# Gated convolution block: both rows of a front in one tanh, one scaling and one gate over two PSUM banks; the norm sums in the convolution's bank; the first tap written to PSUM; five x loads before the loop

## The chip, the cores and the metric

The program runs on the 8 NeuronCores of one Trainium2 chip. Every core does the same work on its own data, and nothing is exchanged between them. The metric is the device time of the slowest core in microseconds (us).

## The reference

x has 4 images of 128 channels, 128 rows and 512 columns, all in float32. Per pixel: an RMS norm over the channels, a projection to 512 channels, a gate, a depthwise 3x3 convolution, a silu, a projection back to 128 channels, and the residual.

```python
y = _rmsnorm2d(x, g_norm)                            # x * rsqrt(mean over channels of x^2 + eps) * g
ab = jnp.einsum('oc,bcft->boft', w_in, y) + b_in[None, :, None, None]
a, b = (ab[:, :H], ab[:, H:])                        # H = 256
y = a * jax.nn.sigmoid(b)
y = conv_general_dilated(y, w_dw, (1, 1), [(1, 1), (2, 0)], feature_group_count=H) + b_dw
y = jax.nn.silu(y)
out = jnp.einsum('co,boft->bcft', w_out, y) + b_out[None, :, None, None]
return x + out
```

## The kernel before

Each core holds one image's half: 64 output rows and the rows they need, as 33 fronts (m) of two rows (front 0 has one) that give 32 pairs of output rows. Channels are the 128 partitions, and a row is 512 elements long. H = 256 is two halves (h) of 128 channels. Half 0 is convolved by TensorE (PE): its gated rows y0 are moved by DMA (move_y) into yb, whose partitions are 4 row phases of 32 channels, and four groups g of 12 matmuls (conv, into the PSUM bank p_blk) do the taps. Half 1 is convolved by VectorE (DVE): nine taps over 1024 elements, the first of them a scaled copy on ScalarE (ACT), first_tap, and eight as (y1 * weight) + sum, tap(m, 0) to tap(m, 7), with the sum in the two PSUM banks p_tap. first_tap writes the SBUF tile z1, tap 0 reads z1 and writes p_tap, and tap 7 reads p_tap and writes z1.

Matmuls of the input projection and of conv run in three passes of split values (a high part and a low rest), so ACT makes the high parts (xn_high, block_high) and GpSimd (POOL) the rests (xn_low, block_low), besides the normalisation (normalise) and the power -0.5 of the mean squares (inverse_rms).

All five engines have a list written out by hand, and every dependence is a semaphore wait on constants. After a hand-made head for fronts 0 and 1, every engine runs one loop over steps s. In step s the projection of front s runs beside the convolution of pair s-2 and the output projection of pair s-3:

- PE: four times project_in(s, i) (3 matmuls into a b bank, 3 into an a bank, for one row of one half) and conv(s-2, g), with project_out(s-3, 0) behind the third conv and project_out(s-3, 1) behind the fourth, then sum_squares(s+3) into p_norm.
- ACT: silu_taps(s-3) first; then four times sigmoid(s, i) (a tanh of the b bank into sig and a second instruction, 0.5 * sig + 0.5) with silu_block(s-2, g) between, and xn_high, square, block_high, and first_tap(s-1) at the end.
- DVE: add_residual(s-4, 1), mean_squares(s+2), then the eight taps of pair s-2 with four gate(s, i) and add_residual(s-3, 0) among them. gate is (a + bias) * sig.
- SP issues all DMA from one queue: gather_ms, store, load(s+4) of x, move_y row by row, send_rinv, spread_rinv (the inverse norm, sent to DRAM and read back spread over the partitions), move_z.

PSUM has eight banks of 128x512 f32: p_norm, p_b, two p_a, p_o, p_blk and two of p_tap. The b bank alternates with p_o only in the head.

## Time and profile before

| | us |
|---|---|
| median of 3 runs (lowest to highest) | 564.87 (564.2 to 564.92) |
| the profiled execution's own time | 563.79 |
| its span on the slowest core | 562.0 |
| spans of the 8 cores | 557.0 to 562.0 |
| PE, DVE, ACT, POOL busy | 514.3, 510.9, 405.4, 282.3 |

The span runs from the first to the last instruction, and the launch around it is the 1.8 us that the own time is longer. Busy times are sums over the instructions. Those of PE are of pipelined matmuls whose ends are modelled, so that a matmul's recorded time reaches beyond the start of the next; how fast PE goes is read from the starts. On ACT and DVE too, an instruction that waits for nothing starts about 0.1 us before the recorded end of the one ahead of it.

### The profile page before, as it was taken

To read this page: it belongs to the slowest core of one execution; us is meant where nothing else is said; L and a number is where in the kernel's file an instruction comes from. 1 tells how busy PE (TensorE), PEld (TensorE's weight loads), DVE (VectorE), ACT (ScalarE), POOL (GpSimd) and SP (SyncE) were. 2 spreads that over 40 slices of the span, in tenths; PEclk is the share of its full clock that TensorE was granted. 3 is DMA by queue.
4 is the path that set the end of the run, shared out by engine and by line. 5 is a ranking of instruction groups with operands and counts; after the bars stand their busy time and mean duration, and the time that the engine had idled before them with its cause. 6 is when DMAs were issued, how large, how long until landed. Compare 5 with 4: busy or idle time off the path is not lost.

```text
span 562.0 us, 8624 instructions; the slowest of 8 cores (557.0 to 562.0 us)
## 1 busy us (share of the span) xinstructions
PE 514.3 (92%) x2836; PEld 387.9 (69%) x2836; DVE 510.9 (91%) x552; ACT 405.4 (72%) x563; POOL 282.3 (50%) x140
## 2 busy tenths in 40 slices
...
GB/s 161 95 150 37 99 129 170 173 154 182 151 168 171 187 178 160 180 171 180 153 172 158 164 179 186 154 187 174 176 172 161 149 177 168 145 136 127 113 75 112
DMA packets 62576, 86.20 MB, mean 153 GB/s; under 512 B 15940, under 2 KB 49348, under 8 KB 62532
## 3 DMA queue, kind: packets, MB, share of 16 engines
...
## 4 chain that ended last, share of the span: by engine, by line
DVE 62%; issue 24%; PE 5%; POOL 5%; DMA 2%; ACT 2%; SPq 1%; DVEq 0%; POOLq 0%
DVE p_tap L579 38%; DVE y L564 14%; DVE z L579 6%; DVE xr L592 3%; PE p_blk L689 1%; POOL yb_lo L344 1%; DMA xr<-x 1%; POOL xn L329 1%; POOL block_lo L350 1%; POOL rinv L321 1%; SPq L269 1%; PE p_o L706 1%; DMA ms_sb<-ms_row 1%; ACT sig L400 1%; PE p_o L708 1%
## 5 line engine op out<-in xcount | busy, mean ns | idle before, releaser
L579 DVE SCALAR_TENSOR_TENSOR p_tap<-y,wdw,p_tap 128x1024 f32<-128x1024 f32 (+1 forms) x200 | 247.2, 1239 | 2.4
L344 POOL TENSOR_TENSOR yb_lo<-yb,yb_hi 128x1024 fp32r<-128x1024 f32 x33 | 72.2, 2187 | 212.0 <-ACT yb_hi L411 212.0
L689 PE MATMUL p_blk<-yb_hi,block_lo 128*128 128x256 f32 x500 | 141.7, 283 | 10.3 <-POOL yb_lo L344 10.3
L689 PE MATMUL p_blk<-yb_hi,block_hi 128*128 128x256 f32 x500 | 141.5, 283 | 0.0
L689 PE MATMUL p_blk<-yb_lo,block_hi 128*128 128x256 f32 x500 | 141.4, 283 | 0.0
L564 DVE SCALAR_TENSOR_TENSOR y<-p_a,bin_sb,sig 128x512 f32<-128x512 f32 x130 | 96.9, 746 | 23.4 <-ACT sig L403 20.7
L400 ACT ACTIVATE sig<-p_b,bin_half 128x512 f32<-128x512 f32 x125 | 85.5, 684 | 40.8 <-PE p_b L645 40.8
L689 PEld LDWEIGHTS p_blk<-yb_hi,block_lo 128*128 128x128 f32 x500 | 95.0, 190 | 17.4 <-issue 8.7
L689 PEld LDWEIGHTS p_blk<-yb_hi,block_hi 128*128 128x128 f32 x500 | 95.1, 190 | 5.3
L403 ACT ACTIVATE sig<-sig,half 128x512 f32<-128x512 f32 x130 | 94.2, 725 | 4.2
L689 PEld LDWEIGHTS p_blk<-yb_lo,block_hi 128*128 128x128 f32 x500 | 95.3, 191 | 0.0
L423 ACT ACTIVATE zb<-p_blk,bblk 128x256 f32<-128x256 f32 x125 | 58.6, 469 | 35.3 <-PE p_blk L689 27.3
L645 PE MATMUL p_b<-xn_hi,win_lo 128*128 128x512 f32 x125 | 66.6, 533 | 18.5 <-ACT sig L400 11.0
L579 DVE SCALAR_TENSOR_TENSOR p_tap<-y,wdw,z 128x1024 f32<-128x1024 f32 (+1 forms) x40 | 81.1, 2045 | 0.0
L321 POOL TENSOR_TENSOR rinv<-ms_sb,neg_half 128x8 f32<-128x8 f32 x33 | 58.3, 1768 | 35.9 <-DMA ms_sb<-ms_row 35.9
L329 POOL TENSOR_TENSOR xn<-xr,rinv_b 128x1024 f32<-128x1024 f32 x30 | 73.3, 2444 | 0.1
L336 POOL TENSOR_TENSOR xn_lo<-xn,xn_hi 128x1024 fp32r<-128x1024 f32 x30 | 72.1, 2404 | 2.2 <-ACT xn_hi L389 2.2
L706 PE MATMUL p_o<-s,wout 128*128 128x512 f32 x124 | 64.9, 605 | 3.6 <-ACT s L445 3.4
L708 PE MATMUL p_o<-z,wout 128*128 128x512 f32 x124 | 64.2, 600 | 0.0
L445 ACT ACTIVATE s<-z,bdw_sb 128x1024 f32<-128x1024 f32 x32 | 39.7, 1240 | 26.0 <-DVE z L579 26.0
L645 PE MATMUL p_a<-xn_hi,win_lo 128*128 128x512 f32 x130 | 52.5, 404 | 0.6 <-DVE y L564 0.6
L645 PE MATMUL p_a<-xn_hi,win_hi 128*128 128x512 f32 x130 | 52.0, 400 | 0.0
...
## 6 DMA issues: line engine op xcount, KB each, us to landing
...
z<-zb SPq DMA_DIRECT2D x128, 128.0 KB, 2.7
...
ms_sb<-ms_row SPq DMA_DIRECT2D x33, 4.0 KB
rinv_dram<-rinv SPq DMA_DIRECT2D x33, 4.0 KB, 4.5
```

Of the source, the lines that this page charges most:

```text
L321: nc.gpsimd.tensor_tensor(rinv[:, m % 2, :], ms_sb[:, m % 2, :], neg_half[:, :], ALU.pow).then_inc(rinv_ready, 1)
L329: nc.gpsimd.tensor_tensor(xn[:, :], front(m), rinv_b[:, m % 2, :], ALU.mult).then_inc(xn_ready, 1)
L336: nc.gpsimd.tensor_tensor(xn_lo[:, m % 2, :], xn[:, :], xn_hi[:, m % 2, :].bitcast(fp32), ALU.subtract).then_inc(xn_lo_ready, 1)
L344: nc.gpsimd.tensor_tensor(yb_lo[:, s, :, 1:1 + TB], yb[:, :, :], yb_hi[:, s, :, 1:1 + TB].bitcast(fp32), ALU.subtract).then_inc(yb_lo_read ...
L400: nc.scalar.activation(s, b_bank(n)[:, :], ACT.Tanh, bias=bin_half[:, HB + h:HB + h + 1], scale=0.5).then_inc(tanh_ready, 1)
L403: nc.scalar.activation(s, s, ACT.Identity, bias=half[:, 0:1], scale=0.5).then_inc(sig_ready, 1)
L564: nc.vector.scalar_tensor_tensor(out=y, in0=a, scalar=bin_sb[:, h:h + 1], in1=s, op0=ALU.add, op1=ALU.mult).then_inc(y_ready, 1)
L579: last = nc.vector.scalar_tensor_tensor(out=after[:, r:r + n, :], in0=y1[:, at:at + n, kw:kw + T], scalar=wdw[:, kh * KW + kw:kh * KW + kw ...
L645: ins = nc.tensor.matmul(psum, w, v, start=i == 0, stop=i == len(todo) - 1)
L689: last = nc.tensor.matmul(conv_bank(n), w[:, g, dp, dj, :], v[:, (m + dp) % BLOCK_SLOTS, g, dj:dj + TB], start=i == 0, stop=i == len(todo) ...
L706: nc.tensor.matmul(bank, wout[:, 1, :], s1[:, m % 2, r, :, :], start=True, stop=False)
L708: nc.tensor.matmul(bank, wout[:, 0, :], z0[:, m % 2, PH * r:PH * (r + 1), :], start=False, stop=True).then_inc(p_o_ready, 1)
```

## The change

- One instruction for both rows: project_b(s, h) writes both rows of one half into the two banks of a new p_b[128, 2, 512], project_a(s, h) into the two of p_a; tanh(s, h) and half_up(s, h) are one ACT instruction of 1024 elements each, and gate0(s) one on DVE. gate1(s) stays one for each row. There are now two b/a exchanges a step in the place of four, each pair of banks having no second one beside it. b of half 1 waits for the tanh of half 0, a of half 1 for gate0, and a of half 0 of the next front for gate1.
- p_norm is half of the bank p_blk: sum_squares(s+3) waits for the last silu_block of its step, and conv(s-2, 0) waits for mean_squares(s+2).
- first_tap writes p_tap, so tap 0 reads p_tap and not z1. Since there is one p_tap, first_tap(m) waits for tap(m-1, 7).
- The orders of all engines' loops are new. project_out(s-3, 0) stands behind the second conv, silu_taps(s-3) behind half_up(s, 0), and move_y moves both rows' quarters one after another when gate0 is done.
- In the head, load(4) of x is issued behind spread_rinv(1), square(4) comes behind the first sigmoid of front 1, and block_high(0) ahead of the second.

```diff
             load(2)
             gather_ms(0)
+            gather_ms(1)
             load(3)
-            gather_ms(1)
             send_rinv(0)
+            spread_rinv(0)
+            send_rinv(1)
             gather_ms(2)
-            send_rinv(1)
-            spread_rinv(0)
             spread_rinv(1)
+            load(4)
+            gather_ms(3)
             send_rinv(2)
-            gather_ms(3)
             spread_rinv(2)
             send_rinv(3)
-            move_y(0, 0)
-            move_y(0, 1)
+            move_y(0)
             spread_rinv(3)
-            load(4)
             for s in range(1, STEPS):
                 if s + 2 >= FAST:
                     gather_ms(s + 2)
...
                 if s + 2 >= FAST:
                     send_rinv(s + 2)
-                move_y(s, 1)
+                move_y(s)
                 if s + 2 >= FAST:
                     spread_rinv(s + 2)
...
+            def tanh(m, h):
+
+                if not valid(m, FRONTS):
+                    return
+                n, first = unit(m, h), halves_of(m)[0]
                 act.wait_ge(b_ready, n + 1)
-                if n >= SIG_SLOTS:
-                    act.wait_ge(y_ready, n - SIG_SLOTS + 1)
-                nc.scalar.activation(s, b_bank(n)[:, :], ACT.Tanh, bias=bin_half[:, HB + h:HB + h + 1], scale=0.5
-                                     ).then_inc(tanh_ready, 1)
-                act.wait_ge(tanh_ready, n + 1)
+                if h == 0 and m >= 1:
+                    act.wait_ge(y0_ready, m)
+                if h == 1 and m >= 1:
+                    act.wait_ge(y1_ready, rows_to(m - 1))
+                nc.scalar.activation(sig[:, h, first:, :], p_b[:, first:, :], ACT.Tanh,
+                                     bias=bin_half[:, HB + h:HB + h + 1], scale=0.5).then_inc(tanh_ready, 1)
+
+            def half_up(m, h):
+                if not valid(m, FRONTS):
+                    return
+                s = sig[:, h, halves_of(m)[0]:, :]
+                act.wait_ge(tanh_ready, unit(m, h) + 1)
                 nc.scalar.activation(s, s, ACT.Identity, bias=half[:, 0:1], scale=0.5).then_inc(sig_ready, 1)
...
+                act.wait_ge(y1_ready, rows_to(m) + 1)
+                if m >= 1:
+                    act.wait_ge(tap_done, len(TAPS) * m)
                 kh, kw = FIRST
                 for r, at, n in tap_runs(m, kh):
-                    last = nc.scalar.activation(z1[:, m % 2, r:r + n, :], y1[:, at:at + n, kw:kw + T], ACT.Copy,
+                    last = nc.scalar.activation(p_tap[:, r:r + n, :], y1[:, at:at + n, kw:kw + T], ACT.Copy,
...
+            block_high(0)
             sigmoid(1, 1)
             blocks_high(1)
-            block_high(0)
-            sigmoid(1, 2)
             first_tap(0)
             block_high(1)
-            sigmoid(1, 3)
             for s in range(2, STEPS):
+                tanh(s, 0)
+                silu_block(s - 2, 0)
+                half_up(s, 0)
                 silu_taps(s - 3)
-                sigmoid(s, 0)
-                silu_block(s - 2, 0)
+                silu_block(s - 2, 1)
                 xn_high(s + 1)
-                sigmoid(s, 1)
-                silu_block(s - 2, 1)
-                sigmoid(s, 2)
+                square(s + 3)
+                tanh(s, 1)
                 silu_block(s - 2, 2)
-                square(s + 3)
-                sigmoid(s, 3)
+                half_up(s, 1)
                 block_high(s)
                 silu_block(s - 2, 3)
                 first_tap(s - 1)
...
+            def gate0(m):
+
+                if not valid(m, FRONTS):
+                    return
+                first = halves_of(m)[0]
+                dve.wait_ge(a_ready, unit(m, 0) + 1)
+                dve.wait_ge(sig_ready, unit(m, 0) + 1)
+                if m >= 2:
...
+                nc.vector.scalar_tensor_tensor(out=y0[:, m % 2, first:, :, :].rearrange("p r t j -> p (r t j)"),
+                                               in0=p_a[:, first:, :].rearrange("p r t -> p (r t)"),
+                                               scalar=bin_sb[:, 0:1],
+                                               in1=sig[:, 0, first:, :].rearrange("p r t -> p (r t)"),
+                                               op0=ALU.add, op1=ALU.mult).then_inc(y0_ready, 1)
...
+                for r in halves_of(m):
                     y = y1[:, (ROWS * m + r) % Y1_ROWS, PAD:TP].rearrange("p (j t) -> p t j", t=PH)
-                    a, s = (v.rearrange("p (t j) -> p t j", t=PH) for v in (a, s))
-                nc.vector.scalar_tensor_tensor(out=y, in0=a, scalar=bin_sb[:, h:h + 1], in1=s,
-                                               op0=ALU.add, op1=ALU.mult).then_inc(y_ready, 1)
+                    a, s = (v.rearrange("p (t j) -> p t j", t=PH) for v in (p_a[:, r, :], sig[:, 1, r, :]))
+                    nc.vector.scalar_tensor_tensor(out=y, in0=a, scalar=bin_sb[:, 1:2], in1=s,
+                                                   op0=ALU.add, op1=ALU.mult).then_inc(y1_ready, 1)
...
-                z = z1[:, m % 2, :, :]
-                before, after = z if i == 0 else p_tap, z if i == len(TAPS) - 1 else p_tap
+                after = p_tap
+                if i == len(TAPS) - 1:
+                    after = z1[:, m % 2, :, :]
+                    if m >= 2:
+                        dve.wait_ge(z1_ready, m - 1)
                 for r, at, n in tap_runs(m, kh):
                     last = nc.vector.scalar_tensor_tensor(
                         out=after[:, r:r + n, :], in0=y1[:, at:at + n, kw:kw + T],
-                        scalar=wdw[:, kh * KW + kw:kh * KW + kw + 1], in1=before[:, r:r + n, :],
+                        scalar=wdw[:, kh * KW + kw:kh * KW + kw + 1], in1=p_tap[:, r:r + n, :],
                         op0=ALU.mult, op1=ALU.add)
...
                 add_residual(s - 4, 1)
                 if s > 2:
                     mean_squares(s + 2)
                 tap(s - 2, 0)
-                gate(s, 0)
                 tap(s - 2, 1)
                 tap(s - 2, 2)
-                gate(s, 1)
+                gate0(s)
                 tap(s - 2, 3)
-                gate(s, 2)
+                add_residual(s - 3, 0)
                 tap(s - 2, 4)
                 tap(s - 2, 5)
-                add_residual(s - 3, 0)
                 tap(s - 2, 6)
-                gate(s, 3)
+                gate1(s)
                 tap(s - 2, 7)
...
+                if m >= FAST + 1:
+                    pe.wait_ge(zb_ready, G * (m - FAST))
...
+            def project_b(m, h):
+                if not valid(m, FRONTS):
+                    return
+                if unit(m, h) >= 1:
+                    pe.wait_ge(tanh_ready, unit(m, h))
+                project(m, h, p_b, HB + h, b_ready)
+
+            def project_a(m, h):
+                if not valid(m, FRONTS):
+                    return
+                if h == 1:
+                    pe.wait_ge(y0_ready, m + 1)
+                elif m >= 1:
+                    pe.wait_ge(y1_ready, rows_to(m - 1))
+                project(m, h, p_a, h, a_ready)
...
+                if g == 0:
+                    pe.wait_ge(ms_read, min(m + FAST + 1, FRONTS))
...
             for s in range(2, STEPS):
-                project_in(s, 0)
+                project_b(s, 0)
                 conv(s - 2, 0)
-                project_in(s, 1)
+                project_a(s, 0)
                 conv(s - 2, 1)
-                project_in(s, 2)
+                project_out(s - 3, 0)
+                project_b(s, 1)
                 conv(s - 2, 2)
-                project_out(s - 3, 0)
-                project_in(s, 3)
+                project_a(s, 1)
                 conv(s - 2, 3)
                 project_out(s - 3, 1)
                 sum_squares(s + 3)
```

On ACT, a step of the loop before begins with the silu of the taps (`s<-z`). `sig<-p_b` is tanh, `sig<-sig` the scaling, `zb<-p_blk` silu_block, `xn_hi<-xn` xn_high and `xsq<-xr` square.

```order
L445 ACTIVATE s<-z,bdw_sb 128x1024
L400 ACTIVATE sig<-p_b,bin_half 128x512
L403 ACTIVATE sig<-sig,half 128x512
L423 ACTIVATE zb<-p_blk,bblk 128x256
L389 ACTIVATE xn_hi<-xn 128x1024
L400 ACTIVATE sig<-p_b,bin_half 128x512
L403 ACTIVATE sig<-sig,half 128x512
L423 ACTIVATE zb<-p_blk,bblk 128x256
L400 ACTIVATE sig<-p_b,bin_half 128x512
L403 ACTIVATE sig<-sig,half 128x512
L423 ACTIVATE zb<-p_blk,bblk 128x256
L380 ACTIVATE xsq<-xr 128x1024
```

The same stretch of the changed kernel, from the tanh that begins a step:

```order
L382 ACTIVATE sig<-p_b,bin_half 128x1024
L414 ACTIVATE zb<-p_blk,bblk 128x256
L390 ACTIVATE sig<-sig,half 128x1024
L436 ACTIVATE s<-z,bdw_sb 128x1024
L414 ACTIVATE zb<-p_blk,bblk 128x256
L370 ACTIVATE xn_hi<-xn 128x1024
L361 ACTIVATE xsq<-xr 128x1024
L382 ACTIVATE sig<-p_b,bin_half 128x1024
L414 ACTIVATE zb<-p_blk,bblk 128x256
L390 ACTIVATE sig<-sig,half 128x1024
L402 ACTIVATE yb_hi<-yb 128x4x256
L414 ACTIVATE zb<-p_blk,bblk 128x256
```

The silu of the taps has moved from the head of the step to the fourth place, behind a tanh, a silu_block and a scaling, and tanh and scaling are half as many with twice the elements.

On DVE, before, from add_residual(s-4, 1) at the head of a step (`y<-p_a` is a gate, `p_tap<-y,wdw` a tap, `xr<-p_o` a residual):

```order
L592 SCALAR_TENSOR_TENSOR xr<-p_o,bout_sb,xr 128x512
L546 TENSOR_SCALAR ms_row<-p_norm 128x256
L579 SCALAR_TENSOR_TENSOR p_tap<-y,wdw,z 128x1024
L564 SCALAR_TENSOR_TENSOR y<-p_a,bin_sb,sig 128x512
L579 SCALAR_TENSOR_TENSOR p_tap<-y,wdw,p_tap 128x1024 x2
L564 SCALAR_TENSOR_TENSOR y<-p_a,bin_sb,sig 128x512
L579 SCALAR_TENSOR_TENSOR p_tap<-y,wdw,p_tap 128x1024
L564 SCALAR_TENSOR_TENSOR y<-p_a,bin_sb,sig 128x2x256
L579 SCALAR_TENSOR_TENSOR p_tap<-y,wdw,p_tap 128x1024 x2
L592 SCALAR_TENSOR_TENSOR xr<-p_o,bout_sb,xr 128x512
```

The changed kernel, from tap 0 of a step to the residual that begins the next:

```order
L580 SCALAR_TENSOR_TENSOR p_tap<-y,wdw,p_tap 128x1024 x3
L547 SCALAR_TENSOR_TENSOR y<-p_a,bin_sb,sig 128x1024
L580 SCALAR_TENSOR_TENSOR p_tap<-y,wdw,p_tap 128x1024
L593 SCALAR_TENSOR_TENSOR xr<-p_o,bout_sb,xr 128x512
L580 SCALAR_TENSOR_TENSOR p_tap<-y,wdw,p_tap 128x1024 x3
L562 SCALAR_TENSOR_TENSOR y<-p_a,bin_sb,sig 128x2x256 x2
L580 SCALAR_TENSOR_TENSOR z<-y,wdw,p_tap 128x1024
L593 SCALAR_TENSOR_TENSOR xr<-p_o,bout_sb,xr 128x512
```

Three taps stand together ahead of gate0, the residual has moved ahead of taps 4 to 6, and tap 0 has the form of the others.

On SP's queue in the head, before, from send_rinv(0) (`xr<-x` is a load of x, `ms_sb<-ms_row` gather_ms, `rinv_b<-rinv_dram` spread_rinv, `yb<-y` move_y):

```order
L219 DMA rinv_dram<-rinv 128x8
L209 DMA ms_sb<-ms_row 128x1x8
L219 DMA rinv_dram<-rinv 128x8
L229 DMA rinv_b<-rinv_dram 128x512
L229 DMA rinv_b<-rinv_dram 128x1024
L219 DMA rinv_dram<-rinv 128x8
L209 DMA ms_sb<-ms_row 128x1x8
L229 DMA rinv_b<-rinv_dram 128x1024
L219 DMA rinv_dram<-rinv 128x8
L245 DMA yb<-y 32x4x256 x4
L229 DMA rinv_b<-rinv_dram 128x1024
L200 DMA xr<-x 128x1024 x2
```

The changed kernel, from gather_ms(0) and gather_ms(1):

```order
L194 DMA ms_sb<-ms_row 128x1x8 x2
L185 DMA xr<-x 128x1024
L204 DMA rinv_dram<-rinv 128x8
L214 DMA rinv_b<-rinv_dram 128x512
L204 DMA rinv_dram<-rinv 128x8
L194 DMA ms_sb<-ms_row 128x1x8
L214 DMA rinv_b<-rinv_dram 128x1024
L185 DMA xr<-x 128x1024
L194 DMA ms_sb<-ms_row 128x1x8
L204 DMA rinv_dram<-rinv 128x8
L214 DMA rinv_b<-rinv_dram 128x1024
L204 DMA rinv_dram<-rinv 128x8
```

The load of front 4 (before, the first of the two in the last row) now stands ahead of gather_ms(3), where before move_y(0) and spread_rinv(3) were ahead of it; the load of front 3 stands behind gather_ms(1).

## Rows read from the trace of the kernel before

**Rows 1.** The page's part 1: engine, busy us (share), xinstructions

```profile
PE 514.3 (92%) x2836; PEld 387.9 (69%) x2836; DVE 510.9 (91%) x552; ACT 405.4 (72%) x563; POOL 282.3 (50%) x140
```

**Rows 2.** One stretch of 100 us: busy PE, PEld, DVE, ACT, POOL; PEclk, DMA, GB/s

```profile
200.00:300.00 100.00, 100.00 (x577) 77.50 (x577) 99.54 (x100) 80.14 (x113) 58.38 (x27) 1.00 0.67 174
```

**Rows 3.** Timeline of PE over one step, then its last row 13 steps on

```profile
260.31 0.50 PE L645 MATMUL p_b<-xn_hi,win_lo 128*128 128x512 f32 x1
...
263.23 0.40 PE L645 MATMUL p_b<-xn_hi,win_lo 128*128 128x512 f32 x1
...
264.63 0.28 PE L689 MATMUL p_blk<-yb_hi,block_lo 128*128 128x256 f32 x1
...
266.08 0.39 PE L645 MATMUL p_b<-xn_hi,win_lo 128*128 128x512 f32 x1
...
268.91 1.02 PE L706 MATMUL p_o<-s,wout 128*128 128x512 f32 x2
...
275.23 0.64 PE L656 MATMUL p_norm<-xsq,ones 128*32 128x256 f32 x8
...
476.69 0.64 PE L656 MATMUL p_norm<-xsq,ones 128*32 128x256 f32 x8
```

**Rows 4.** Who waited for whom on PE, 100 to 500 us

```profile
PE p_b L645 <- ACT sig L400: 0.5, 1, 0.5
```

**Rows 5.** Timeline of DVE in the same step, then the first tap at the start

```profile
261.39 2.77 DVE L579 SCALAR_TENSOR_TENSOR p_tap<-y,wdw,z 128x1024 f32<-128x1024 f32 x1
...
264.73 2.60 DVE L579 SCALAR_TENSOR_TENSOR p_tap<-y,wdw,p_tap 128x1024 f32<-128x1024 f32 x2
...
58.97 1.28 DVE L579 SCALAR_TENSOR_TENSOR p_tap<-y,wdw,z 128x1024 f32<-128x1024 f32 x1
```

**Rows 6.** Timeline of POOL in the same step

```profile
260.65 2.41 POOL L329 TENSOR_TENSOR xn<-xr,rinv_b 128x1024 f32<-128x1024 f32 x1
```

**Rows 7.** Timeline of ACT in the same step

```profile
269.11 0.47 ACT L423 ACTIVATE zb<-p_blk,bblk 128x256 f32<-128x256 f32 x1 [0.69 <-PE p_blk L689]
...
269.48 1.05 ACT L380 ACTIVATE xsq<-xr 128x1024 f32<-128x1024 f32 x1
...
276.08 1.25 ACT L445 ACTIVATE s<-z,bdw_sb 128x1024 f32<-128x1024 f32 x1 [0.76 <-DVE z L579]
```

**Rows 8.** ACT groups of one shape over the run

```profile
L403 ACT ACTIVATE sig<-sig,half 128x512 f32<-128x512 f32 x130 | 94.2, 725 | 4.2
...
L400 ACT ACTIVATE sig<-p_b,bin_half 128x512 f32<-128x512 f32 x125 | 85.5, 684 | 40.8 <-PE p_b L645 40.8
...
L389 ACT ACTIVATE xn_hi<-xn 128x1024 fp32r<-128x1024 f32 x32 | 33.6, 1051 | 2.5 <-DVE xn L531 1.5 <-POOL xn L329 1.0
...
L389 ACT ACTIVATE xn_hi<-xn 128x512 fp32r<-128x512 f32 x1 | 0.6, 630 | 6.5 <-DVE xn L531 6.5
```

**Rows 9.** Timeline of ACT in the first 60 us

```profile
30.24 1.06 ACT L389 ACTIVATE xn_hi<-xn 128x1024 fp32r<-128x1024 f32 x1 [1.48 <-DVE xn L531]
...
39.78 1.06 ACT L380 ACTIVATE xsq<-xr 128x1024 f32<-128x1024 f32 x1 [8.48 <-DMA xr<-x]
...
46.44 1.04 ACT L411 ACTIVATE yb_hi<-yb 128x1024 fp32r<-128x1024 f32 x1
...
55.48 1.06 ACT L411 ACTIVATE yb_hi<-yb 128x1024 fp32r<-128x1024 f32 x1 [4.63 <-DMA yb<-y]
```

**Rows 10.** The DMA-issuing queue of SP in the first 60 us

```profile
15.70 1.39 SPq L229 DMA_DIRECT2D rinv_b<-rinv_dram  x2
...
31.95 0.93 SPq L200 DMA_DIRECT2D xr<-x  x2
...
49.82 2.46 SPq L245 DMA_DIRECT2D yb<-y  x4
```

**Rows 11.** POOL, then PE, before the first convolution

```profile
56.61 2.17 POOL L344 TENSOR_TENSOR yb_lo<-yb,yb_hi 128x1024 fp32r<-128x1024 f32 x1 [2.25 <-ACT yb_hi L411]
...
58.93 0.55 PE L689 MATMUL p_blk<-yb_hi,block_lo 128*128 128x256 f32 x1 [8.26 <-POOL yb_lo L344]
```

More of the change, by code:

```diff
@@ L12 @@
 G = 128 // Q
[L13 removed]
+X_SLOTS, Y1_SLOTS, BLOCK_SLOTS = 9, 4, 3
 FAST = 4
@@ L42, in halves_of, with unit, rows_to @@
         return [r for r in range(ROWS) if ROWS * m - 1 + r >= 0]
-    def units_to(m):
-        return sum(HB * len(halves_of(i)) for i in range(m))
-    def unit(m, r, h):
-        return units_to(m) + h * len(halves_of(m)) + halves_of(m).index(r)
-    def unit_of(m, i):
-        if not valid(m, FRONTS) or i >= HB * len(halves_of(m)):
-            return None
-        h, at = divmod(i, len(halves_of(m)))
-        return units_to(m) + i, halves_of(m)[at], h
-    UNITS = units_to(FRONTS)
+    def unit(m, h):
+        return HB * m + h
+    UNITS = HB * FRONTS
+    def rows_to(m):
+        return ROWS * m + 1
     def first_token(m):
         return PT - len(halves_of(m)) * T
-    FILL = units_to(3)
-    def b_bank(n):
-        return p_o if n < FILL and n % 2 else p_b
-    def tanh_before(n):
-        return n - 1 if n <= FILL else n
     LAST_CONV = G * (PAIRS - 1)
     def conv_bank(n):
-        return (p_blk, p_a[0], p_a[1], p_b)[n - LAST_CONV if n > LAST_CONV else 0][:, 0:TB]
+        return (p_blk[:, :], p_a[:, 0, :], p_a[:, 1, :], p_b[:, 0, :])[n - LAST_CONV if n > LAST_CONV else 0][:, 0:TB]
     TWO_OUT = ROWS * (PAIRS - 2)
     def out_bank(n):
-        return p_norm if n > TWO_OUT and n % 2 else p_o
+        return p_b[:, 1, :] if n > TWO_OUT and n % 2 else p_o[:, :]
     def tap_runs(m, kh):
```

125 lines of the change are left out of this document (51 added, 74 removed).

## The prediction, made before the changed kernel was run

> **What bounds the kernel now.** I began with the busy shares: PE and DVE are near level over the run [rows 1], and in the middle both read full, 100.00 and 99.54 of 100 us [rows 2]. Busy time cannot tell which of the two sets the pace, so I went to the timelines. On PE the starts stand close through the whole step: from the first p_b at 260.31 to the end of the first conv at 263.23, six projection matmuls in 1.40 (263.23 to 264.63), twelve conv matmuls in 1.45 (264.63 to 266.08), and so on to the norm sums at 275.23 [rows 3]. Thirteen steps later the same row is at 476.69, so a step is 201.46 / 13 = 15.50. The list of waits has a single one for PE between 100 and 500 us, 0.5 us long [rows 4]. PE has nothing to wait for and 15.5 us of work: **it is the bound of the loop**.
>
> DVE looks as full, but not by its own work. Tap 0 takes 2.77 against 1.28 for the same instruction at 58.97, before POOL is in its loop, and two other taps take 2.60 together [rows 5]. POOL normalises from 260.65 to 263.06 [rows 6], and tap 0, which reads two SBUF tiles, ends 1.1 behind that, at 264.16. It is held off by POOL. DVE's own demand is 15.5 - 1.4 = about 14.1.
>
> The first 60 us are another regime. PE stands idle 8.26 before the first conv at 58.93 [rows 11]. ACT stands 8.48 at square(4), whose x is loaded by the issue at 31.95 [rows 9, 10], and behind it wait both sigmoids of front 1 and all that follows.
>
> **Part by part.** I count a step from its first p_b = 0; conv 0 ends at 2.92.
>
> *Tap 0 from PSUM.* 2.77 becomes 1.28. On DVE that is 1.4, on the path nothing, since PE is the bound. The new wait is first_tap(m) on tap(m-1, 7): it can no longer run beside the taps. Behind it on ACT stands tanh of the next step, which needs b at 1.4 anyway, and DVE's tap 0 waits for it: a copy of 1.05 [rows 8] and two hand-overs, 1.2, of which add_residual and mean_squares cover about 1.0. DVE comes to some 14.2 of 15.5. The cover is 1.3; if it were gone, DVE would be the bound.
>
> *Merged instructions.* A copy on ACT costs 0.630 for 512 and 1.051 for 1024 elements, so 512 more cost 0.42 [rows 8]. tanh: 0.684 + 0.42 = 1.10. Scaling: 0.725 + 0.42 = 1.15. That frees 4 x 0.684 + 4 x 0.725 - 2 x 2.25 = 1.1 us of ACT a step, which is worth nothing by itself. On PE the 24 projection, 48 conv, 4 output and 4 norm matmuls of a step are the same as before, and so is the number of changes between them.
>
> *The new order.* PE: b0 to 1.4, conv 0 to 2.92, a0 (1.40), conv 1 (1.45), project_out(s-3, 0) at 5.77, where it needs silu_taps. On ACT silu_taps stands behind silu_block(s-2, 0), which needs conv 0. A silu_block starts 0.20 behind the start of PE's next matmul (269.11 against 268.91), and 0.37 later the next instruction can start [rows 3, 7]. Then the scaling takes 1.15, of which 0.1 overlaps, silu_taps 1.25 [rows 7], and I take 0.05 for the semaphore: 0.20 + 0.37 + 1.05 + 1.25 + 0.05 = 2.92 behind conv 0. PE wants it after 1.40 + 1.45 = 2.85, less the 0.12 by which weights are loaded ahead (1.45 / 12), so 2.73. **PE waits 0.2 in each step**, where before silu_taps came first and project_out one conv later. From step 4 to the last norm sums there are 26 steps: +5.2. Bounds: if the second 512 elements cost as much as the first (1.45) it is 0.5 a step, +13; if the chain is just short enough, none.
>
> The other new waits I find covered. b1 at 7.5 needs the tanh of b0 (2.8); a1 at 10.3 needs gate0, which starts when the scaling is done (4.7) and ends at 6.0; a0 of the next front at 18.4 needs gate1 (13.7). Between b0 and conv 0 mean_squares has from the norm sums' end, about 0.2, until 1.5. silu_block 3 ends at 13.9, a microsecond ahead of the norm sums. move_y has four DMAs from 6.0 on; in the head four took from 49.82 to 55.44 to land [rows 9, 10], so block_high can start at 12.0 or so, which is when ACT gets to it, and block_low is done near 15.4, where conv 0 of the next step wants it at 17.0. SP has send_rinv ahead of move_y; what is behind it, spread_rinv and move_z, has a microsecond or more left.
>
> The Trainium skill, Perfetto Trace Analysis, Optimizing Tensor Performance (Matmuls), says that independent matmul groups should rotate through different PSUM banks so that the evacuation of one overlaps the next group; this change gives that up for a and b. By that rule alone a step would pay a tanh and a gate, 1.10 + 1.27, or 60 us in 26 steps. In this kernel's order conv and output matmuls of 4.6 or more stand between two uses of either pair, so I price it at nothing.
>
> *The head.* load(4) now stands behind spread_rinv(1), which before was issued by 17.1 [rows 10]: x is there by 25, and ACT's 8.48 are gone. Following the new lists, xn_high(2) starts at 30.8 (30.24 before; DVE has a gate and a build ahead), tanh(1, 0) 31.8, scaling 32.9, square(4) 34.0, block_high(0) 35.0 (46.44 before [rows 9]), block_low(0) 36.1 to 38.3 (2.2 as in [rows 11]). move_y(1) waits for that and goes at 38.3 against 49.82 [rows 10]: 11.5 earlier. It lands 5.6 later at 43.9, block_high(1) to 45.0, block_low(1) to 47.3, conv 0 at 47.4 against 58.93 [rows 11]: 11.5 again. The other additions, load(3) behind gather_ms(1) and the builds of DVE in another order, I cost at nothing: they lie beside the way of the first inverse norms over DRAM, whose last leg is issued only at 15.70 [rows 10]. Bounds: only the 8.48, or 2 us more than 11.5 for what a chain of twelve stations may be misread.
>
> *The tail* is DVE's taps, which no POOL work disturbs before or after: gate0 saves 0.1, first_tap comes later. I take 0 with 1 on either side.
>
> **Sum.** -11.5 + 5.2 = -6.3, on the profiled execution's 563.79 (span 562.0 and 1.8 around it): 557.5. The median of the runs is 1.1 above that execution, so **558.6**.
>
> **Rivals.**
>
> 1. *No wait at project_out.* ACT is a little faster than I add up, the step stays 15.50: -11.5, 553.4. For it: 0.2 is the difference of two sums near 3. Against it: each term has its row. Chance 0.20.
> 2. *The head gives less.* What ended the head was not x but the normalisation chain over DRAM, or load(3) comes too late: -8.5 + 5.2, 561.6. For it: SP's list in the head is serial. Chance 0.13.
> 3. *Slower.* One mechanism, at project_out: a merged ACT instruction gains nothing over two, the scaling takes 1.45, PE waits 0.5 a step, +13.0 - 11.5, **566.4**. It decides from 0.45 a step on. For it: all PE waits of the loop cost in full, there being no slack in PE. Against it: 1.051 against 0.630 [rows 8]. Chance 0.09.
> 4. *DVE was the bound.* Then the 1.4 of tap 0 count in full in every step: 564.9 - 11.5 - 26 x 1.4 = 517. PE's one wait and its even starts speak against it [rows 3, 4]. The Trainium skill, Perfetto Trace Analysis, Identifying the Most-Contended Engine, judges Tensor by its weight loads and not by matmul busy time, and names the engine with the highest occupancy; here that gives DVE (99.54 against 77.50 [rows 2]), and the trace's starts on PE say otherwise. Chance 0.03.
>
> **How the numbers follow.** My forecast has the other 0.55, and within it the range 556 to 561.5 (0.1 to 0.3 a step, 1 for the head and tail). The range of 8 in 10 goes down past rival 1, to 551, and up past rival 2, to 564.5; rivals 3 and 4 and the ends of the others are outside. A measurement of this kernel tells about 0.2%, 1.1 us, from no change. Faster by more: 0.87 (forecast, rivals 1, 2 and 4, less their upper ends); within: 0.05; slower: 0.08.
>
> **What would show it.** In the profile after: the first conv near 47.5; no wait of ACT for x at square(4); norm sums 15.7 apart; about 0.2 us a step of PE (or its weight loads) waiting for the silu of the taps on project_out; tap 0 at 1.28 and DVE with about a microsecond idle a step, ended by p_o and sig; scaling near 1.15. I am wrong if PE waits at another place in each step (p_a for gate0, conv for ms_row or yb_lo), or if the starts on PE are closer than before.

## The result

| | before | after |
|---|---|---|
| median of 4 runs each (lowest to highest), us | 564.89 (564.2 to 565.75) | 557.72 (556.45 to 558.95) |
| ratio (95% interval) | | 0.987 (0.983 to 0.990) |
| the profiled execution, its span | 563.79, 562.0 | 556.51, 554.7 |
| spans of the 8 cores | 557.0 to 562.0 | 552.2 to 554.7 |

The kernel is 7.2 us faster; 558.6 was forecast. Here and below, ratios leave out executions in which one half of the chip ran at a lower clock, so that a median can lie above what its ratio says.

### The profile page after: what moved, and what is told of

It reads as the page before. It is cut to its first block, busy times and chain, and to the rows that moved or that the text cites. A ratio compares the mean times of both kernels' runs of the same rounds, so it can differ in the third digit from the quotient of the medians.

```text
span 554.7 us, 8338 instructions; the slowest of 8 cores (552.2 to 554.7 us)
## 1 busy us (share of the span) xinstructions
PE 515.1 (93%) x2836; PEld 387.4 (70%) x2836; DVE 486.6 (88%) x520; ACT 372.3 (67%) x435; POOL 277.6 (50%) x140
## 4 chain that ended last, share of the span: by engine, by line
PE 85%; DVE 5%; DMA 4%; POOL 2%; issue 2%; ACT 1%; SPq 0%; DVEq 0%; ACTq 0%; POOLq 0%
PE p_blk L699 31%; PE p_b L642 16%; PE p_a L642 15%; PE p_o L714 10%; PE p_o L716 9%; PE p_blk L655 3%; DVE p_tap L580 2%; DVE zb L510 1%; POOL rinv L302 1%; DMA rinv_b<-rinv_dram 1%; DMA ms_sb<-ms_row 1%; DMA rinv_dram<-rinv 1%; DMA yb<-y 1%; DMA xr<-x 1%; DVE y L547 0%
## 5 line engine op out<-in xcount | busy, mean ns | idle before, releaser
L580 DVE SCALAR_TENSOR_TENSOR p_tap<-y,wdw,p_tap 128x1024 f32<-128x1024 f32 (+1 forms) x240 | 290.2, 1215 | 7.3 <-ACT p_tap L425 2.0
L382 ACT ACTIVATE sig<-p_b,bin_half 128x1024 f32<-128x1024 f32 (+1 forms) x66 | 72.8, 1104 | 63.0 <-PE p_b L642 63.0
L699 PEld LDWEIGHTS p_blk<-yb_hi,block_lo 128*128 128x128 f32 x500 | 95.3, 191 | 15.5 <-issue 8.5
L302 POOL TENSOR_TENSOR rinv<-ms_sb,neg_half 128x8 f32<-128x8 f32 x33 | 54.5, 1653 | 46.2 <-DMA ms_sb<-ms_row 46.2
L642 PE MATMUL p_b<-xn_hi,win_lo 128*128 128x512 f32 x130 | 67.9, 522 | 9.3 <-DVE xn_lo L526 5.8
L390 ACT ACTIVATE sig<-sig,half 128x1024 f32<-128x1024 f32 (+1 forms) x66 | 74.5, 1129 | 0.1
L593 DVE SCALAR_TENSOR_TENSOR xr<-p_o,bout_sb,xr 128x512 f32<-128x512 f32 x62 | 46.6, 751 | 27.7 <-PE p_o L716 27.7
L714 PE MATMUL p_o<-s,wout 128*128 128x512 f32 x124 | 66.6, 619 | 3.7 <-ACT s L436 3.7
L425 ACT ACTIVATE p_tap<-y,wdw 128x1024 f32<-128x1024 f32 (+1 forms) x40 | 37.3, 944 | 33.3 <-DVE z L580 33.3
L642 PE MATMUL p_a<-xn_lo,win_hi 128*128 128x512 f32 x130 | 52.1, 401 | 0.0
```

What stands on the lines that cost most here:

```text
L302: nc.gpsimd.tensor_tensor(rinv[:, m % 2, :], ms_sb[:, m % 2, :], neg_half[:, :], ALU.pow).then_inc(rinv_ready, 1)
L382: nc.scalar.activation(sig[:, h, first:, :], p_b[:, first:, :], ACT.Tanh, bias=bin_half[:, HB + h:HB + h + 1], scale=0.5).then_inc(tanh_re ...
L390: nc.scalar.activation(s, s, ACT.Identity, bias=half[:, 0:1], scale=0.5).then_inc(sig_ready, 1)
L580: last = nc.vector.scalar_tensor_tensor(out=after[:, r:r + n, :], in0=y1[:, at:at + n, kw:kw + T], scalar=wdw[:, kh * KW + kw:kh * KW + kw ...
L642: ins = nc.tensor.matmul(psum, w, v, start=i == 0, stop=i == len(todo) - 1)
L699: last = nc.tensor.matmul(conv_bank(n), w[:, g, dp, dj, :], v[:, (m + dp) % BLOCK_SLOTS, g, dj:dj + TB], start=i == 0, stop=i == len(todo) ...
```

## The profile after

The page's part 1, its chain that ended last, and the window that answers to [rows 2]:

```profile
PE 515.1 (93%) x2836; PEld 387.4 (70%) x2836; DVE 486.6 (88%) x520; ACT 372.3 (67%) x435; POOL 277.6 (50%) x140
...
PE 85%; DVE 5%; DMA 4%; POOL 2%; issue 2%; ACT 1%; SPq 0%; DVEq 0%; ACTq 0%; POOLq 0%
...
200.00:300.00 100.00, 100.00 (x565) 75.43 (x565) 92.52 (x96) 72.61 (x86) 54.43 (x26) 1.00 0.70 166
```

DVE's busy time fell by 24 us and its share of the window from 99.54 to 92.52; PE is as full as before. PE has 85% of the chain that ended last.

PE: the norm sums of front 6, then one step, to compare with [rows 3], then the last norm sums:

```profile
79.72 0.64 PE L655 MATMUL p_blk<-xsq,ones 128*32 128x256 f32 x8
...
251.88 0.64 PE L655 MATMUL p_blk<-xsq,ones 128*32 128x256 f32 x8
...
252.45 0.50 PE L642 MATMUL p_b<-xn_hi,win_lo 128*128 128x512 f32 x1
...
253.94 0.28 PE L699 MATMUL p_blk<-yb_hi,block_lo 128*128 128x256 f32 x1
...
255.38 0.40 PE L642 MATMUL p_a<-xn_hi,win_lo 128*128 128x512 f32 x1
...
256.76 0.29 PE L699 MATMUL p_blk<-yb_hi,block_lo 128*128 128x256 f32 x1
...
258.27 1.12 PE L714 MATMUL p_o<-s,wout 128*128 128x512 f32 x2
...
259.24 1.02 PE L716 MATMUL p_o<-z,wout 128*128 128x512 f32 x2
...
267.52 0.64 PE L655 MATMUL p_blk<-xsq,ones 128*32 128x256 f32 x8
...
486.69 0.64 PE L655 MATMUL p_blk<-xsq,ones 128*32 128x256 f32 x8
```

The blocks of a step are b0 (252.45), conv 0 (253.94), a0 (255.38), conv 1 (256.76), project_out (258.27). From the norm sums of one step to the next it is 15.64 us; from those of front 6 (79.72) to those of front 32 (486.69) it is 406.97 / 26 = 15.653. Before it was 15.50 on most cores, 15.53 on the slowest. Conv 1 takes 1.51 and the two matmuls on s 0.97, where conv 0 takes 1.44.

ACT in that step (start, duration; in brackets idle before and its releaser):

```profile
251.83 1.12 ACT L425 ACTIVATE p_tap<-y,wdw 128x1024 f32<-128x1024 f32 x1 [1.08 <-DVE z L580]
...
254.14 1.12 ACT L382 ACTIVATE sig<-p_b,bin_half 128x1024 f32<-128x1024 f32 x1 [1.20 <-PE p_b L642]
...
255.58 0.47 ACT L414 ACTIVATE zb<-p_blk,bblk 128x256 f32<-128x256 f32 x1 [0.32 <-PE p_blk L699]
...
255.95 1.14 ACT L390 ACTIVATE sig<-sig,half 128x1024 f32<-128x1024 f32 x1
...
257.00 1.23 ACT L436 ACTIVATE s<-z,bdw_sb 128x1024 f32<-128x1024 f32 x1
```

The silu of the taps runs from 257.00 to 258.23, and project_out starts at 258.27.

DVE in that step; "x3" is three taps in one row:

```profile
252.99 3.93 DVE L580 SCALAR_TENSOR_TENSOR p_tap<-y,wdw,p_tap 128x1024 f32<-128x1024 f32 x3
...
257.18 1.28 DVE L547 SCALAR_TENSOR_TENSOR y<-p_a,bin_sb,sig 128x1024 f32<-128x1024 f32 x1 [0.26 <-ACT sig L390]
...
260.30 0.75 DVE L593 SCALAR_TENSOR_TENSOR xr<-p_o,bout_sb,xr 128x512 f32<-128x512 f32 x1 [0.64 <-PE p_o L716]
...
267.63 0.75 DVE L593 SCALAR_TENSOR_TENSOR xr<-p_o,bout_sb,xr 128x512 f32<-128x512 f32 x1 [0.24 <-PE p_o L716]
```

The taps take 1.31 each, tap 0 among them (2.77 before, [rows 5]), and DVE waits 0.26, 0.64 and 0.24.

The head, to compare with [rows 9 to 11] (SPq is the queue that issues DMAs, L214 spread_rinv, L510 the builds of the convolution's weight blocks):

```profile
21.21 0.31 SPq L204 DMA_DIRECT2D rinv_dram<-rinv  x1
...
26.02 0.32 SPq L214 DMA_DIRECT2D rinv_b<-rinv_dram  x1
...
40.04 2.44 SPq L228 DMA_DIRECT2D yb<-y  x4
...
31.22 1.22 DVE L520 TENSOR_TENSOR xn<-xr,rinv_b 128x1024 f32<-128x1024 f32 x1 [2.23 <-DMA rinv_b<-rinv_dram]
...
37.03 7.11 DVE L510 TENSOR_TENSOR zb<-eye,wblk 32x128 f32<-32x128 f32 x12
...
32.48 1.06 ACT L370 ACTIVATE xn_hi<-xn 128x1024 fp32r<-128x1024 f32 x1 [4.34 <-DVE xn L520]
...
35.63 1.04 ACT L361 ACTIVATE xsq<-xr 128x1024 f32<-128x1024 f32 x1
...
36.58 1.04 ACT L402 ACTIVATE yb_hi<-yb 128x1024 fp32r<-128x1024 f32 x1
...
44.17 1.06 ACT L441 ACTIVATE block_hi<-zb 128x1024 fp32r<-128x1024 f32 x1 [4.37 <-DVE zb L510]
...
37.69 2.28 POOL L325 TENSOR_TENSOR yb_lo<-yb,yb_hi 128x1024 fp32r<-128x1024 f32 x1 [7.37 <-ACT yb_hi L402]
...
39.93 2.42 POOL L310 TENSOR_TENSOR xn<-xr,rinv_b 128x1024 f32<-128x1024 f32 x1
...
49.90 0.55 PE L699 MATMUL p_blk<-yb_hi,block_lo 128*128 128x256 f32 x1 [8.13 <-POOL yb_lo L325]
```

ACT no longer waits at square(4). The first conv stands at 49.90 in place of 58.93. Two rows are not as forecast: xn_high(2) at 32.48, later than before, and twelve small builds on DVE that take 7.11 us.

xn_high(2) starts anywhere from 30.25 to 32.48 on the eight cores of the kernel after, because their first DMAs land at different times. So the stations of the head are compared as medians over the 8 cores of each kernel's profiled execution (us):

| kernel | xn_high(2) starts | first conv starts | between | step |
|---|---|---|---|---|
| before | 29.44 | 57.88 | 28.4 | 15.50 |
| after | 31.52 | 48.92 | 17.4 | 15.655 |
| after, run again | 31.62 | 49.01 | 17.4 | 15.65 |
| silu_taps first | 31.46 | 48.93 | 17.5 | 15.50 |
| load(4) late | 29.91 | 50.58 | 20.7 | 15.65 |
| rinv first | 30.27 | 47.66 | 17.4 | 15.65 |
| builds early | 32.39 | 49.16 | 16.8 | 15.65 |
| before, load(4) early | 30.66 | 52.41 | 21.8 | 15.50 |
| three edits | 31.13 | 47.83 | 16.7 | 15.50 |
| three edits, POOL waits | 30.77 | 48.12 | 17.4 | 15.50 |
| old order of ACT | 30.82 | 52.85 | 22.0 | 15.65 |
| first tap in z1 | 31.12 | 49.50 | 18.4 | 16.02 |
| three edits, first tap in z1 | 31.48 | 48.24 | 16.8 | 16.01 |

The step is the median over the cores too. The rows from "silu_taps first" on are the experiments below. The kernel after, run again, had the ratio 0.986 (0.983 to 0.989). Kernels with the same list up to xn_high(2) (after, run again, silu_taps first, first tap in z1) start it between 31.12 and 31.62, so half a microsecond there is chance.

## The experiments

My theory after the result: the head gave 9.0 and not 11.5, for two reasons (the inverse norms of front 2 come late, the builds are held off by POOL); the loop costs 0.155 a step because project_out waits for silu_taps; tap 0 is worth nothing. The rivals are that the loop's cost has another source, that the load is the whole head, and that DVE's margin is smaller than I think.

**1. silu_taps first.**

```diff
             for s in range(2, STEPS):
+                silu_taps(s - 3)
                 tanh(s, 0)
                 silu_block(s - 2, 0)
                 half_up(s, 0)
-                silu_taps(s - 3)
```

> The kernel after with silu_taps(s-3) moved to the front of ACT's step, ahead of tanh(s, 0); nothing else. My theory: the first output projection waits 0.18 us in each step for this silu, and nothing else makes the step longer than PE's work. There are 1.2 us of idle on ACT between first_tap and tanh, which the silu fills. Then the norm sums stand 15.47 to 15.50 apart where they stand 15.65 apart, and the time falls by 26 x 0.17 = 4.4 us, to 553.3 (552 to 554.5). Rival A: the 0.15 a step comes from another place, such as a and b each having one pair of banks; then the silu's place changes nothing, 557.7. Rival B: the silu now delays tanh(s, 0) and with it the gate and DVE, and the step stays at 15.65 or grows: 557.7 to 560.

Measured: 552.81, ratio 0.981 (0.979 to 0.984) beside a before of 563.09. PE and ACT of core 0:

```profile
250.25 0.64 PE L655 MATMUL p_blk<-xsq,ones 128*32 128x256 f32 x8
...
256.62 1.02 PE L714 MATMUL p_o<-s,wout 128*128 128x512 f32 x2
...
265.76 0.64 PE L655 MATMUL p_blk<-xsq,ones 128*32 128x256 f32 x8
...
251.25 1.21 ACT L436 ACTIVATE s<-z,bdw_sb 128x1024 f32<-128x1024 f32 x1
...
252.51 1.12 ACT L382 ACTIVATE sig<-p_b,bin_half 128x1024 f32<-128x1024 f32 x1
```

The step is 15.51 here, 15.495 over 26 steps; the silu fills ACT's idle time ahead of tanh, which starts at once when b is there. The two matmuls on s take 0.86 (256.62 to 257.48), not 0.97. The whole 0.16 a step was this one wait. Both rivals fall. Against the ratio of the kernel after it is 0.5% (2.9 us), where 4.4 us (0.8%) were expected; the two intervals allow for the difference, and the starts give 26 x 0.16 = 4.1.

**2. load(4) late.** `load(4)` goes back from behind `spread_rinv(1)` to behind `spread_rinv(3)`.

> The kernel after with load(4) of x back at its old place, behind spread_rinv(3). My theory: nearly all of the gain of the change is this one transfer. x(4) then lands when it did before, square(4) starts near 38 to 40 again and everything behind it with it, so the first conv moves from 49.9 back to about 54 (square(4) 2 to 4 later than 35.6, since the sigmoid of front 1 is already ahead of it), that is +4: 561.7 (560 to 563). The part of the head's gain that then remains (58.9 to 54) belongs to the new order of ACT. Rival: the load is all of it, the first conv comes at 58.9 and the time is 566.5. Rival 2: the load has no part, 557.7.

Measured: 558.21, ratio 0.992 (0.990 to 0.994): 0.5% above the kernel after, 3 us. In the trace square(4) waits 3.12 for x (8.48 before), xn_high(2) starts 1.6 earlier, and the first conv stands at 50.6, only 1.7 later. So the load is a small part of the gain in this order; both rivals fall, and my +4 was too much.

**3. load(4) in the other order.** The kernel before, with `load(4)` alone moved up to behind `spread_rinv(1)`.

> The kernel before with load(4) of x moved from behind spread_rinv(3) to behind spread_rinv(1), as in the change; every other list is that of before. In the kernel after, taking the early load back cost 1.7 us at the first conv, since the new order of ACT has the sigmoid of front 1 ahead of square(4). Here square(4) stands ahead of that sigmoid. My theory: the load alone takes away ACT's 8.48 us at square(4), but xn_high(2) comes about 2 us later, as in the kernel after; the first conv then comes 6 us earlier, near 52 as a median over the cores (57.9 before), the step stays 15.50 apart, and the time is 0.989 of before (0.987 to 0.992). Rival: the new order is what brings the gain, the load is worth the same 1.7 here: 0.997.

Measured: ratio 0.987 (0.982 to 0.992), from two executions only. The first conv goes from 57.88 to 52.41, the step stays at 15.50. One moved line gives as much as the whole change: 5.5 us at the head and no loss in the loop. That is the theory, and the rival (0.997) falls.

**4. The old order of ACT.**

```diff
+            square(4)
             sigmoid(1, 0)
-            square(4)
-            block_high(0)
             sigmoid(1, 1)
             blocks_high(1)
+            block_high(0)
```

> The kernel after with ACT's order in the head as before: square(4) ahead of the sigmoid of front 1, then both halves of the sigmoid and blocks_high(1), and block_high(0) only then; x is loaded early as in the change. In the kernel before, the early load alone brought the first conv from 57.9 to 52.4. Theory: the other 3.4 us of the head, to 48.9, are this order: block_high(0) goes 5 us later here, block_low(0) ends and move_y(1) starts 5 us later, and the first conv stands near 53 (52 to 54.5) as a median over the cores; 0.994 of before. Rival: the merged instructions and the other lists bring the 3.4, and the first conv stays within 1 us of 48.9; 0.987.

Measured: 566.08, ratio 1.000 (0.996 to 1.004). The first conv stands at 52.85, as expected. (The 0.994 was wrongly added up: from the stations it is -5.0 at the head and +4.0 in the loop, 0.998.) With runs 2 and 3 the first conv is a table of two by two: load late and old order 57.9, load early 52.4 (52.9 in the changed kernel), new order 50.6, both 48.9. The load gives 5.5 alone and 1.7 behind the new order; the order gives 7.3 alone and 3.5 to 3.9 behind the load. So the two are not terms that can be added.

**5. rinv first.** `load(4)` goes behind `spread_rinv(2)`.

> The kernel after with load(4) issued behind spread_rinv(2) in place of ahead of send_rinv(2). My theory: the 4 KB write of the inverse norms takes 4.8 us in place of 1.4 because the 512 KB of x(4) and of spread_rinv(1) are in the queues ahead of it. Then spread_rinv(2) goes at 22 to 23 in place of 26.02, xn_high(2) starts at 30.2 in place of 32.48, and the first conv comes 2.2 earlier, at 47.7: 555.5 (555 to 556.5). Rival: spread_rinv(1) alone holds the write up, the load has no part, and the first conv stays at 49.9: 557.7.

Measured: 554.50, ratio 0.986 (0.984 to 0.987). SP, POOL and DVE of the slowest core, core 4:

```profile
21.47 0.31 SPq L204 DMA_DIRECT2D rinv_dram<-rinv  x1
...
24.03 0.32 SPq L214 DMA_DIRECT2D rinv_b<-rinv_dram  x1
...
26.52 2.35 POOL L331 TENSOR_TENSOR block_lo<-zb,block_hi 128x1024 fp32r<-128x1024 f32 x1
...
26.94 3.03 DVE L526 TENSOR_TENSOR xn_lo<-xn,xn_hi 128x1024 fp32r<-128x1024 f32 x1
```

From send_rinv(2) to spread_rinv(2) it is 2.56 in place of 4.81 (21.21 to 26.02): the load of x did stand in the way of that 4 KB write. The Trainium skill, DMA: Bandwidth & Descriptors, Queues, rings and completion order, says that each DMA engine takes the descriptors of one ring in order; by that rule, the trace agrees (4.81 against 2.56; as medians over the cores 4.6 against 1.9). But of 2.2 only 1.3 reach xn_high(2) and the first conv (47.66). On this core xn_low(1) at 26.94 takes 3.03 in place of 1.22, beside POOL's row at 26.52, and normalise(2) comes behind it. That is not the reason on the other seven, where xn_low(1) takes 1.23. DVE of core 0:

```profile
27.17 1.23 DVE L526 TENSOR_TENSOR xn_lo<-xn,xn_hi 128x1024 fp32r<-128x1024 f32 x1
...
28.72 0.75 DVE L562 SCALAR_TENSOR_TENSOR y<-p_a,bin_sb,sig 128x512 f32<-128x512 f32 x1 [0.33 <-ACT sig L390]
...
29.39 1.21 DVE L520 TENSOR_TENSOR xn<-xr,rinv_b 128x1024 f32<-128x1024 f32 x1
```

normalise(2), at 29.39, follows gate1(0) without a wait. In the kernel after, it waited 1.55 for the inverse norms in the median. So the load's part is used up at 1.3, and the 0.8 by which xn_high(2) is still later than before goes with gate1(0), which the new list puts ahead of normalise(2) and for which the prediction had 0.6.

**6. The builds early.**

```diff
+            build_blocks(0, 1, 0)
             normalise(2)
-            build_blocks(0, 1, 0)
+            build_blocks(0, 1, 1)
             xn_low(2)
+            build_blocks(1, 1, 0)
             gate0(1)
-            build_blocks(0, 1, 1)
-            build_blocks(1, 1, 0)
             build_blocks(1, 1, 1)
```

> The kernel after with the last four groups of block builds on DVE spread over its idle time ahead of gate0(1), where no POOL instruction runs. My theory: the twelve small builds that take 7.11 us behind gate0(1) are held off by POOL's block_low(0) and normalise(3); three are left there now and end by 38. blocks_high(1) then starts near 39.8 in place of 44.17, and the first conv waits only for move_y(1), which lands near 45.7: conv at 49.0 in place of 49.90, 556.8 (556 to 557.7). Rival: the builds are slow by themselves at that place, whatever POOL does; then the groups that were moved take twice their 0.23 us each wherever they stand, normalise(2) and gate0(1) come later and the first conv later by 1 or more: 558.7 or more.

Measured: 557.39, ratio 0.989 (0.987 to 0.991). DVE's last builds, then ACT's blocks_high(1) and block_high(1):

```profile
36.18 0.79 DVE L510 TENSOR_TENSOR zb<-eye,wblk 32x128 f32<-32x128 f32 x3
...
38.78 1.04 ACT L441 ACTIVATE block_hi<-zb 128x1024 fp32r<-128x1024 f32 x1
...
44.90 1.06 ACT L402 ACTIVATE yb_hi<-yb 128x1024 fp32r<-128x1024 f32 x1 [3.82 <-DMA yb<-y]
```

The three builds left take 0.79, 0.26 each, and blocks_high(1) starts at 38.78 (44.17). From xn_high(2) to the first conv it is 16.8 in place of 17.4. But xn_high(2) came 0.9 later, so that in sum nothing was gained, and the expected 0.9 us did not come: six of the builds now stand ahead of normalise(2), and on seven of the eight cores they took 2.5 to 2.65 (2.51 on this one) beside POOL's blocks_low(0). The builds are slow only beside POOL; the rival's "wherever they stand" falls, but its effect, a later normalise(2), came all the same.

**7. POOL moved on purpose.** The three edits of runs 1, 5 and 6 in one kernel, and then the same with a wait more on POOL.

> The kernel after with three edits together: silu_taps(s-3) ahead of tanh(s, 0), load(4) behind spread_rinv(2), and the block builds spread ahead of gate0(1). One by one they gave 0.16 us a step (4.2), 1.3 us and 0.6 us less 0.9 at the first conv. Theory: they add up, as they touch different places: the step is 15.50, the first conv stands near 47.3 as a median over the cores, and the time is 5.5 us below the kernel after, 0.977 of before (0.974 to 0.980). Rival: with the wait at the first output projection gone DVE becomes the bound, the step stops at 15.55 or more, and the gain is 3 us or less.

Measured: 551.88, ratio 0.977 (0.974 to 0.981). The step is 15.50 and the first conv stands at 47.83, where 47.3 was expected: the edits add up, less the 0.9 of run 6. The ratio is the lowest of the study, 0.9% below the kernel after and 2.3% below before, though its interval overlaps that of run 1; of the gain 4.1 us are the silu of run 1.

```diff
             inverse_rms(3)
+            pool.wait_ge(xn_ready, 3)
             blocks_low(0)
```

> The same three edits and one wait more: POOL starts blocks_low(0) only when normalise(2) is done on DVE. With load(4) behind spread_rinv(2) the inverse norms of front 2 were there earlier, but DVE's xn_low(1) ran 3.03 us in place of 1.22 beside POOL's inverse_rms(3) and blocks_low(0). Theory: DVE is held off by POOL there; with blocks_low(0) moved away xn_low(1) takes 1.2 to 2, xn_high(2) starts about a microsecond earlier than in the three edits alone, and so does the first conv. Rival: what holds xn_low(1) is inverse_rms(3) alone, or DVE is then held at the builds and gate0(1) in its place; the first conv does not move.

Measured: 552.91, ratio 0.979 (0.976 to 0.983). DVE and POOL of the slowest core:

```profile
27.29 1.23 DVE L527 TENSOR_TENSOR xn_lo<-xn,xn_hi 128x1024 fp32r<-128x1024 f32 x1
...
32.06 3.55 DVE L511 TENSOR_TENSOR zb<-eye,wblk 32x128 f32<-32x128 f32 x6
...
36.90 2.81 DVE L511 TENSOR_TENSOR zb<-eye,wblk 32x128 f32<-32x128 f32 x3
...
32.22 2.35 POOL L331 TENSOR_TENSOR block_lo<-zb,block_hi 128x1024 fp32r<-128x1024 f32 x1 [7.27 <-DVE xn L521]
...
37.38 2.17 POOL L325 TENSOR_TENSOR yb_lo<-yb,yb_hi 128x1024 fp32r<-128x1024 f32 x1 [2.82 <-ACT yb_hi L403]
```

xn_low(1) takes 1.23 on every core. In the three edits it took that on six cores already, and 1.75 and 1.87 on the other two, so there was little to win. And the hold-off has moved: the six builds at 32.06 take 3.55 (1.38 in the kernel after) from the moment that blocks_low(0) runs, and three at 36.90 take 2.81 beside block_low(0). xn_high(2) comes 0.4 earlier, which may be chance, and the first conv gains nothing (48.12). The rival was right in its second half: what lies beside POOL's 2.2 to 2.4 us is held instead, here the builds.

**8. The first tap in z1 again.**

```diff
-                if m >= 1:
-                    act.wait_ge(tap_done, len(TAPS) * m)
+                if m >= 2:
+                    act.wait_ge(z1_ready, m - 1)
...
-                    last = nc.scalar.activation(p_tap[:, r:r + n, :], y1[:, at:at + n, kw:kw + T], ACT.Copy,
+                    last = nc.scalar.activation(z1[:, m % 2, r:r + n, :], y1[:, at:at + n, kw:kw + T], ACT.Copy,
...
+                before = z1[:, m % 2, :, :] if i == 0 else p_tap
...
-                        scalar=wdw[:, kh * KW + kw:kh * KW + kw + 1], in1=p_tap[:, r:r + n, :],
+                        scalar=wdw[:, kh * KW + kw:kh * KW + kw + 1], in1=before[:, r:r + n, :],
```

> The kernel after with the first tap written to z1 again and tap 0 reading z1, so that tap 0 reads two SBUF tiles as in the kernel before; first_tap(m) then waits for the silu of pair m-2 in place of tap(m-1, 7). My theory: this edit of the change is worth nothing on the path, since PE sets the pace. Tap 0 takes 2.4 to 2.8 us again beside POOL's normalise, DVE has 14.2 + 1.4 = 15.6 us of work less the hand-over of first_tap, and the step is 15.65 as in the kernel after: 0.987 of before. Rival: DVE is so near its limit that 15.6 us of work make it the bound: a step of 15.8 or more, 4 us and more, 0.994 or above.

> The same edit in the kernel with the three edits, whose step is 15.51 since no engine waits at the first output projection. Theory: there too the step stays within 0.03 of 15.51 and the time within 1 us of the three edits, 0.977 to 0.980 of before, since tap 0 can then start ahead of its old hand-over. Rival: PE's 15.50 leaves DVE no room for 15.6: the step grows by 0.1 or more, 3 us, 0.983 of before; then the tap written to PSUM is what lets the faster order be used at all.

Measured: in the kernel after 568.92, ratio 1.010 (1.002 to 1.019); in the three edits 568.35, ratio 1.007 (1.003 to 1.010). My theory falls in both, by 2.4% and 2.9%, each ratio being to the kernel before timed beside it; the steps, 16.0 in the place of 15.65 and 15.50, say the same. DVE and POOL of the slowest core (core 4) of the first kernel, then DVE of core 1:

```profile
272.60 3.47 DVE L581 SCALAR_TENSOR_TENSOR p_tap<-y,wdw,z 128x1024 f32<-128x1024 f32 x1
...
272.57 2.40 POOL L310 TENSOR_TENSOR xn<-xr,rinv_b 128x1024 f32<-128x1024 f32 x1
...
269.85 1.29 DVE L581 SCALAR_TENSOR_TENSOR p_tap<-y,wdw,z 128x1024 f32<-128x1024 f32 x1
```

POOL's normalise starts at 272.57 and tap 0 at 272.60. Tap 0 is held off for all of it and ends at 276.07, 1.1 behind POOL's end, as it did before [rows 5, 6]; there it had started 0.7 into POOL's instruction and took 2.77, here it takes 3.47. DVE then has 14.2 + 2.2 = 16.4 us of work, and from this tap 0 to the next it is 16.41, with 0.14 idle: in such a step DVE is the bound.

Not every step is such a step. On core 1 tap 0 falls ahead of normalise in about half of them and takes 1.29, and DVE then waits 0.9 to 1.3 for the others. Over 26 steps tap 0 takes 2.87 in the mean on core 0 and 2.31 on core 1, where before it took 2.63 to 2.67 on every core. The mean steps go with it: 16.03 and 15.75 on these two, whose granted clocks are 0.988 and 0.984, and 16.16 on core 4, whose clock is 0.971. So a longer mean hold-off is not enough to explain the loss: core 1 has a shorter one and loses 0.1 a step. Before, tap 0 varied from 2.1 to 3.2 (1.3 once), and the mean step was 15.50 all the same; in the new order the long ones last 16.4 and more and the short ones do not make it good. What in the new order takes that slack away (the one pair of banks for a and b, the place of first_tap, or the lists) was not tried. **In the new order the tap from PSUM is what keeps DVE from being the bound**, worth 13 us. That it is worth nothing in the old order follows only from PE being the bound there: no run has the old order with this tap.

## Why the prediction was right, and where it was not

| term | predicted | measured, slowest core | median over cores |
|---|---|---|---|
| head | -11.5 | -8.8 (norm sums of front 6, 88.49 to 79.72) | -9.5 (-9.0 at the first conv) |
| loop, 26 steps | +5.2 | +3.2 (15.53 to 15.65) | +4.0 (15.50 to 15.655) |
| tail | 0 | -1.7 | -0.3 |
| sum | -6.3 | -7.3 | -5.8 |

- *PE is the bound of the loop.* Right: with 1.4 us of DVE work gone the step didn't shrink by anything, and run 1 brings it back to exactly 15.50.
- *A wait of 0.2 at project_out(s-3, 0).* Right in place and cause, 0.155 in size. The chain's pieces came as summed: scaling 1.14, silu 1.23, silu_block 0.20 behind the next matmul. From the end of conv 0 it was 257.00 + 1.23 - 255.38 = 2.85 and not 2.92. The list of waits doesn't name it; it shows in the starts alone.
- *Merged instructions* 1.12 and 1.14 (1.10 and 1.15 forecast), and no other new wait on PE. Giving up the second bank pair cost nothing, as priced: with one pair each for a and b the step of run 1 is 15.50.
- *Tap 0 worth 0, cover 1.3.* In line with the runs against before, since PE is the bound; and so was "if it were gone, DVE would be the bound". What I missed is that the term belongs to the new order: with the old tap in the new order the time is 13 us longer, 1% above before (run 8). By the prediction's own numbers DVE would have stood at 14.2 + 1.4 = 15.6 there, over PE's 15.5. (The two rows it took the 1.4 from give 2.77 - 1.28 = 1.5; for the mean step 1.4 is right.)
- *The head, the step that failed.* "xn_high(2) starts at 30.8", 0.6 later than before: it started 2.1 later (medians), 1.5 more than forecast. "The other additions ... I cost at nothing: they lie beside the way of the first inverse norms over DRAM": the load of x lay across the way of the inverse norms of front 2, not beside it. Run 5 gives 1.3 of it back. Then the chain from xn_high(2) to the first conv, 28.7 to 16.6 forecast, was 17.4. Run 6 shows 0.6 of these 0.8 to be the builds, whose new place behind gate0(1) I had costed at nothing too. From the slowest core: 37.03 + 7.11 holds blocks_high(1), and behind it on ACT stand first_tap(0) and block_high(1), which was ready to start when its DMAs had landed.
- *The tail.* Forecast at 0 with 1 on either side; in the median it is -0.3. Most of the -1.7 is the slowest core's: before, its last output matmuls ran at 0.50 of the clock (1.2 GHz of 2.4), after, the first of them still near the full one. Two rows of the windows, before and then after (last three numbers: granted clock, DMA share, GB/s):

```profile
552.00:554.00 2.00, 2.00 (x3) 0.97 (x4) 0.00 (x0) 0.00 (x0) 0.00 (x0) 0.50 0.65 262
```

```profile
546.00:548.00 2.00, 1.98 (x4) 0.96 (x5) 0.00 (x0) 0.00 (x0) 0.00 (x0) 0.87 0.65 262
```

Six of the eight cores of before have 65.0 to 65.1 us from the last norm sums to the start of DVE's last instruction, cores 3 and 5 have 66.5; after, it is 64.7 to 64.8 on seven cores and 66.2 on one. PE stood idle 3.44 and 3.47 us ahead of these matmuls; why the clock falls earlier on some cores was not tried.

That the sum came out close is in part luck: the head's shortfall of 2.7 was met by 2.0 in the loop and 1.7 in the tail on that core.
